# A table read as contiguous runs, its product in four column groups, an earlier first gather, and alternating half-width matmuls

### What does this kernel compute?

```
combined  = embeddings + lora_a @ lora_b * 2.0          # (50257, 192), lora_a is (50257, 16)
col_norms = max(sqrt(sum(combined**2, axis=0)), 1e-8)   # (1, 192)
x = take(combined / col_norms * magnitude, tokens)      # (16, 256, 192)
# layer 0: bi-directional WKV attention (h @ Wk.T, h @ Wv.T, h @ Wr.T), squared-relu mix, 8 experts (top 2)
# layer 1: random-feature attention, GELU MLP, shared and 3 routed gated experts
```

### What does the change do?

The two tables go to separate regions of each buffer, so that a partition's 14 rows arrive as one contiguous run of each. The product with the LoRA rows goes by row number to one of four column groups of 32 (16 of each used), and a separate product of a load's LoRA rows with themselves is added; the norm's last steps are changed to sum the groups. Weight pieces go to other buffers, so the first chunk's gather and embedding product (`opening`, the first three slots of the order) can precede the rest. The remaining rows (tail) and the magnitude are loaded first. `last_channels` takes its five terms in turn, each for both halves.

```diff
-        tab = [b[:, 0:ROWS * CR].rearrange("p (j c) -> p j c", c=CR) for b in (big_a[0], big_b[0], big_a[1], big_b[1])]
-        emb_main = a["embeddings"][0:MAIN * P, :].rearrange("(p n j) d -> n p j d", p=P, j=ROWS)
-        gram = PS[0][0:RANK, 0, 0:CR]
+        tab_e, tab_l = [b[:, 0:NE] for b in bigs], [b[:, NE:NE + NL] for b in bigs]
+        emb_main = a["embeddings"][0:MAIN * P, :].rearrange("(p n j) d -> n p (j d)", p=P, j=ROWS)
+        gram = PS[1][:, 0, 0:C]
+        lora_gram = PS[1][:, 1, 0:P]
-        wpiece = [v[:].rearrange("p a t c -> p (a t c)")[:, 0:PIECE] for v in tok]
+        wpiece = [norm2[:, 0:PIECE], xh2[:].rearrange("p s a b -> p (s a b)").bitcast(F32)[:, 0:PIECE]]
...
+        def opening(stage, first, last):
+            for slot in list(half_pass(None, None, (0, 0)))[first:last]:
+                stage(*slot)
...
# sync engine (loads); opening(stage, 0, 3) now stands ahead of this loop
-                    sp.dma_start(tab[b][:, :, 0:C], emb_main[it * RING + b]).then_inc(table_in[b], 16)
-                    sp.dma_start(tab[b][:, :, C:CR], lora_main[it * RING + b]).then_inc(table_in[b], 16)
+                    sp.dma_start(tab_e[b], emb_main[it * RING + b]).then_inc(table_in[b], 16)
+                    sp.dma_start(tab_l[b], lora_main[it * RING + b]).then_inc(table_in[b], 16)
...
# GpSimd
-            pool.wait_ge(piece_lo, PIECES + 1)
-            all_passes(pool, stage)
+            opening(stage, 0, OPENED)
+            all_passes(pool, stage, OPENED)
...
# TensorE
                     for j in range(ROWS):
-                        last = nc.tensor.matmul(gram, tab[b][:, j, C:CR], tab[b][:, j, :], start=False, stop=False, skip_group_check=True)
+                        q = j % QUADS * (P // QUADS)
+                        nc.tensor.matmul(gram[q:q + RANK], tab_l[b][:, j * RANK:(j + 1) * RANK], tab_e[b][:, j * C:(j + 1) * C],
+                                         start=False, stop=False, skip_group_check=True)
+                    for cols in (slice(0, P), slice(P, NL)):
+                        x = tab_l[b][:, cols]
+                        last = nc.tensor.matmul(lora_gram[0:cols.stop - cols.start, 0:cols.stop - cols.start], x, x,
+                                                start=False, stop=False, skip_group_check=True)
                     last.then_inc(table_mm, 1)
+            pe.wait_ge(const_dve, 4)
+            opening(stage, 0, OPENED)
...
             def last_channels(col, name, bank, s):
-                for b in range(2):
-                    last = by_channel(PS[s][b * C1:(b + 1) * C1, bank, col:col + SEQ], halves(name, P, C), s, b * SEQ, (b + 1) * SEQ)
+                terms = halves(name, P, C)
+                for n, (w, plane, rows) in enumerate(terms):
+                    for b in range(2):
+                        last = nc.tensor.matmul(PS[s][b * C1:(b + 1) * C1, bank, col:col + SEQ], w, xh[s][0:rows, plane, b * SEQ:(b + 1) * SEQ],
+                                                start=(n == 0), stop=(n == len(terms) - 1))
                 return last
```

More of the change, by code:

```diff
@@ L52, in lm_tower @@
     TAIL = V - MAIN * P
-    CR = C + RANK
-    assert LOADS % RING == 0 and 0 < TAIL <= P
+    NE, NL = ROWS * C, ROWS * RANK
+    QUADS = 4
+    assert LOADS % RING == 0 and 0 < TAIL <= P and NL <= 2 * P
     with ExitStack() as ctx:
@@ L95, in lm_tower @@
             COLS[name], at = at, at + n
-        assert at == PIECES * PIECE and PIECES == LOADS // RING and PIECE <= 2 * TILES * C
+        assert at == PIECES * PIECE and PIECES == LOADS // RING and PIECE <= STREAMS * 3 * CHUNK // 2
         proj0 = sb("proj0", [P, 2, HK0 * MF], F16)
@@ L146, in lm_tower @@
         XA = [v[:, 1] for v in tok]
-        wpiece = [v[:].rearrange("p a t c -> p (a t c)")[:, 0:PIECE] for v in tok]
         HV1 = DH + 1
-        norm = [sb(f"norm{s}", [P, TILES * HEADS * HV1]) for s in range(STREAMS)]
+        NW = TILES * HEADS * HV1
+        norm2 = sb("norm2", [P, STREAMS * NW])
+        norm = [norm2[:, s * NW:(s + 1) * NW] for s in range(STREAMS)]
         NX = [n[:, 0:TILES * C].rearrange("p (t c) -> p t c", t=TILES) for n in norm]
-        CV = [n[:].rearrange("p (q e) -> p q e", e=HV1) for n in norm]
+        CV = [n.rearrange("p (q e) -> p q e", e=HV1) for n in norm]
         HV = [sb(f"heads{s}", [P, TILES * HEADS, HV1]) for s in range(STREAMS)]
-        xh = [sb(f"xh{s}", [P, 3, CHUNK], F16) for s in range(STREAMS)]
-        exp_r = [v[:].rearrange("p a b -> p (a b)").bitcast(F32) for v in xh]
+        xh2 = sb("xh2", [P, STREAMS, 3, CHUNK], F16)
+        xh = [xh2[:, s] for s in range(STREAMS)]
+        exp_r = [v.rearrange("p a b -> p (a b)").bitcast(F32) for v in xh]
+        wpiece = [norm2[:, 0:PIECE], xh2[:].rearrange("p s a b -> p (s a b)").bitcast(F32)[:, 0:PIECE]]
         idx = [sb(f"idx{s}", [P, TILES], I32) for s in range(STREAMS)]
@@ L169, in lm_tower @@
         PS = [ctx.enter_context(nc.psum_tensor(f"ps{s}", [P, 4, 512], F32)) for s in range(STREAMS)]
-        loaded, ident_in, mag_in = sem("weights_loaded"), sem("ident_in"), sem("mag_in")
+        loaded, ident_in = sem("weights_loaded"), sem("ident_in")
         proj_set, proj_dve = sem("proj_set"), sem("proj_dve")
@@ L177, in lm_tower @@
         table_in = [sem(f"table_in{b}") for b in range(RING)]
+        tail_in = sem("tail_in")
         table_mm = sem("table_mm")
@@ L261, in half_pass, with all_passes @@
                     yield name, k, *chunk
-        def all_passes(eng, stage):
+        def opening(stage, first, last):
+            for slot in list(half_pass(None, None, (0, 0)))[first:last]:
+                stage(*slot)
+        def all_passes(eng, stage, opened):
             def run(mid, old, new):
@@ L268, in all_passes @@
             end = (PASSES - 1) * UNIT
-            run(None, None, (0, 0))
+            opening(stage, opened, None)
             run((0, 0), None, (1, 0))
@@ L277, in all_passes @@
             run(None, (1, end), None)
+        OPENED = 3
         block = ctx.enter_context(nc.Block())
         projbd = HV[0][:].rearrange("p q e -> p (q e)")[:, 0:HEADS * MF]
-        tab = [b[:, 0:ROWS * CR].rearrange("p (j c) -> p j c", c=CR) for b in (big_a[0], big_b[0], big_a[1], big_b[1])]
-        NSQ = ROWS * C
-        squares = [ws[:, 0:NSQ], ws[:, NSQ:2 * NSQ]]
-        sqsum = ws[:, 2 * NSQ:3 * NSQ]
-        emb_main = a["embeddings"][0:MAIN * P, :].rearrange("(p n j) d -> n p j d", p=P, j=ROWS)
-        lora_main = a["lora_a"][0:MAIN * P, :].rearrange("(p n j) d -> n p j d", p=P, j=ROWS)
-        gram = PS[0][0:RANK, 0, 0:CR]
-        gram_sb = small[0][0:RANK, :, :].rearrange("p a b -> p (a b)")[:, 0:CR]
-        cross = big_a[0][0:RANK, 0:C]
+        bigs = (big_a[0], big_b[0], big_a[1], big_b[1])
+        tab_e, tab_l = [b[:, 0:NE] for b in bigs], [b[:, NE:NE + NL] for b in bigs]
+        tail_e, tail_l = decay_row[0:TAIL].rearrange("p g t -> p (g t)")[:, 0:C], decay_row[0:TAIL].rearrange("p g t -> p (g t)")[:, C:C + RANK]
+        squares = [ws[:, 0:NE], ws[:, NE:2 * NE]]
+        sqsum = ws[:, 2 * NE:3 * NE]
+        emb_main = a["embeddings"][0:MAIN * P, :].rearrange("(p n j) d -> n p (j d)", p=P, j=ROWS)
+        lora_main = a["lora_a"][0:MAIN * P, :].rearrange("(p n j) d -> n p (j d)", p=P, j=ROWS)
+        gram = PS[1][:, 0, 0:C]
+        lora_gram = PS[1][:, 1, 0:P]
+        zeros = CTX[1][:].rearrange("p b j c -> p (b j c)")
+        gram_sb = small[0][:].rearrange("p a b -> p (a b)")[:, 0:C]
+        blocks = small[1][:].rearrange("p a b -> p (a b)")[:, 0:P]
+        block_of = stab[0][:, 0, 0:P // RANK]
+        lora_b8 = H[1][:, 0, :]
+        cross = big_b[0][:, 0:C]
         colsum = big_a[1][:, 0:C]
-        colmag = big_a[1][:, C:2 * C]
         both = [(wo, "WoT"), (ln_cols, "ln_cols"), (ln2_cols, "ln2_cols"), (wu, "wu")]
@@ L303, in lm_tower @@
             (router0_b[:], a["router0_b"]), (experts_b, a["experts_b"]), (b1[:], a["b1"]), (b2, a["b2"]),
-            (router1_b[:], a["router1_b"]), (lora_b[:], a["lora_b"]), (iota8[:], a["iota8"].broadcast_to([P, E0])),
+            (router1_b[:], a["router1_b"]), (lora_b[:], a["lora_b"]), (gscale[:], a["magnitude"].broadcast_to([P, C])), (iota8[:], a["iota8"].broadcast_to([P, E0])),
             (ln1_rows[:, 0, :], a["ln1_g"].broadcast_to([P, C])), (ln1_rows[:, 1, :], a["ln1_b"].broadcast_to([P, C])),
         ]
-        NORM_STEPS = 7 + 4 + 4 + SEGS
+        loads += [(lora_b8[i * RANK:(i + 1) * RANK], a["lora_b"]) for i in range(P // RANK)]
+        NORM_STEPS = 3 + 3 + 4 + 4 + SEGS
         @block.sync
@@ L312, in _ @@
             sp.dma_start(ident[:], a["ident"]).then_inc(ident_in, 16)
[L313 to L317, removed]
-                    sp.dma_start(tab[b][:, :, 0:C], emb_main[it * RING + b]).then_inc(table_in[b], 16)
-                    sp.dma_start(tab[b][:, :, C:CR], lora_main[it * RING + b]).then_inc(table_in[b], 16)
[L321 to L329, removed]
```

(141 more changed lines are left out.)

### What did one profiled run look like?

The page is one execution under the profiler, slowest core; times in us unless marked ns, Lnnn a source line. Parts: engine busy times, 40 slices in busy tenths (PEclk is TensorE's granted clock), DMA queues, the critical chain, the costliest instruction groups (busy, mean ns, idle before and its releaser), DMA issues.

```text
span 1728.2 us, 19770 instructions
## 1 busy us (share of the span) xinstructions
PE 1334.2 (77%) x7394; PEld 895.8 (52%) x7394; DVE 1053.0 (61%) x2119; ACT 566.7 (33%) x773; POOL 220.4 (13%) x300
## 2 busy tenths in 40 slices
PE   5778732657897689867986699769976997699778
PEld 2334311425564657554756475536653765476645
DVE  2555647277657675767476746784678467746423
ACT  2545431214422342243324232423251415241221
POOL 5000021211021102010201120022002200100000
PEclk9999855776899689968996799779977997699779
DMA  9999700000000000000000000000000000000000
GB/s 229 263 257 266 188 10 0 10 1 0 1 11 10 1 1 11 10 0 1 11 10 1 2 11 10 1 1 11 1 10 0 11 1 10 1 1 1 10 1 10
DMA packets 113501, 59.68 MB, mean 35 GB/s; under 512 B 54907, under 2 KB 110500, under 8 KB 113412
## 3 DMA queue, kind: packets, MB, share of 16 engines
q1 hardware_dynamic: 109076, 52.14, 12.0%
q0 software_dynamic: 4336, 6.36, 1.5%
HBM read 55.34 MB, written 3.15 MB: 34 GB/s over the span
## 4 chain that ended last, share of the span: by engine, by line
PE 53%; DVE 22%; issue 18%; ACT 4%; POOL 2%; DVEq 0%; DMA 0%; POOLq 0%; ACTq 0%
PE ps L1060 19%; PE ps L1066 7%; PE ps L1252 5%; PE ps L1216 5%; PE ps L1142 3%; PE ps L1228 3%; PE ps L1200 2%; DVE ws L784 2%; PE ps L1103 2%; DVE stab L907 2%; DVE tok L889 1%; PE ps L1068 1%; DVE xh L736 1%; ACT xh L489 1%; DVE big_b L807 1%
## 5 line engine op out<-in xcount | busy, mean ns | idle before, releaser
L1060 PE MATMUL ps<-xh,wcat 128*128 128x512 f16 (+1 forms) x1800 | 399.8, 382 | 48.4 <-DVE xh L736 45.3
L1060 PEld LDWEIGHTS ps<-xh,wcat 128*128 128x128 f16 (+1 forms) x1800 | 168.3, 103 | 250.1 <-DVE xh L736 51.7
L1103 PE MATMUL ps<-ident,norm 128*64 128x128 f32 (+1 forms) x384 | 69.3, 339 | 166.3 <-DVE norm L688 94.0
L590 ACT ACTIVATE big_a<-ps 128x512 f32<-128x512 f32 x96 | 57.3, 597 | 340.5 <-PE ps L1060 340.4
L1066 PE MATMUL ps<-wcat,xh 128*128 128x384 f16 (+3 forms) x1120 | 151.3, 274 | 13.1 <-DVE xh L736 9.1
L377 POOL TENSOR_TENSOR rstd<-rstd,half 128x4 f32<-128x4 f32 x64 | 69.5, 1086 | 699.6 <-DVE rstd L684 696.6
L1103 PEld LDWEIGHTS ps<-ident,norm 128*64 128x64 f32 (+1 forms) x384 | 51.8, 155 | 180.9 <-DVE norm L688 99.3
L610 DVE TENSOR_TENSOR ws<-ws 128x2688 f32<-128x2688 f32 x28 | 82.8, 2958 | 96.4 <-ACT ws L455 96.4
L1252 PE MATMUL ps<-down,big_b 128*128 128x192 f32 x768 | 134.9, 328 | 6.6 <-DVE big_b L999 6.6
L1252 PEld LDWEIGHTS ps<-down,big_b 128*128 128x128 f32 x768 | 125.2, 190 | 15.0 <-DVE big_b L999 10.5
L999 DVE TENSOR_TENSOR big_b<-ps,big_a 128x512 f32<-128x512 f32 x96 | 66.4, 691 | 105.0 <-PE ps L1060 98.8
(11 more groups left out here) (216 smaller groups left out, 2114.9 us busy)
## 6 DMA issues: line engine op xcount, KB each, us to landing
big_a<-in_embeddings SPq DMA_DIRECT2D x14, 1344.0 KB, 11.1
big_b<-in_embeddings SPq DMA_DIRECT2D x14, 1344.0 KB, 11.3
tok<-in_wcat SPq DMA_DIRECT2D x7, 494.5 KB, 7.9
tok<-in_wcat SPq DMA_DIRECT2D x14, 247.2 KB, 4.8
out<-tok SPq DMA_DIRECT2D x8, 384.0 KB
big_a<-in_lora_a SPq DMA_DIRECT2D x14, 112.0 KB, 7.3
big_b<-in_lora_a SPq DMA_DIRECT2D x14, 112.0 KB, 7.2
down<-in_down POOLq DMA_DIRECT2D x1, 1152.0 KB, 12.3
```

What stands on the lines that cost most here:

```text
L590: nc.scalar.activation(big_a[s][:, at_:at_ + CHUNK], bank[:, 0, :], ACT.Silu, scale=1.0 / WSCALE).then_inc(*ex_act.step(s))
L1060: last = nc.tensor.matmul(dst, w, xh[s][0:rows, plane, t0:t1], start=(n == 0), stop=(n == len(terms) - 1))
L1103: last = nc.tensor.transpose(bank[0:chans.stop - chans.start, src[part], t * P:(t + 1) * P], NX[s][:, t, chans], ident[:])
```

### How fast was the old version?

| | before |
|---|---|
| time, median of 3 (us) | 1729.69 (1728.92 to 1731.67) |
| the profiled execution's own time (us) | 1729.96 |
| its span in the profile (us) | 1728.2 |
| busy share of the span: TensorE, VectorE, ScalarE, GpSimd | 77%, 61%, 33%, 13% |
| DMA packets, bytes | 113,501, 59.68 MB |
| of these under 512 B, under 2 KB | 54,907, 110,500 |
| table loads: 28 of 1344 KB and 28 of 112 KB, issue to landing (us) | 11.1 to 11.3 and 7.2 to 7.3 |
| weight pieces: 7 of 494.5 KB, 14 of 247.2 KB, issue to landing (us) | 7.9 and 4.8 |

### What did the forecast say?

The prediction took the load stage, until 203 us, to be bound by the DMA engines. From 1729.7 us it subtracted 60 (loads), 12 (early gather) and 4 (half-width matmuls), about 1654 us, range 1628 to 1690.

### What happened to the run time?

Change in run time: -4.0%.

The kernel with the change takes 1661.3 us (median of 4 runs, 1659.67 to 1665.34) against 1730.68 us of the kernel before (4 runs): a ratio of 0.9602, 95% interval 0.958 to 0.9623, faster by some 69 us. The profiled execution took 1659.67 us, with a span of 1657.9 us.

A forecast was written before the change was run, and what follows sets the result against it.

The forecast's parts named there:

- That the stage is bound by the transfers: Load stage, until 203 us: DMA engines busy over 100% at 262 to 265 GB/s, no compute engine full.
- That the 64 B pieces, nearly half of all packets, are what goes: Load stage packets: 54,907 of 113,501 under 512 B; runs of 10,752 B and 896 B replace 768 B and 64 B.
- About 60 us off the loads: Load stage: at an estimated 370 GB/s the transfers take 132 us in place of 195.
- The sum of 48.8 MB: Load stage: the bytes taken to move at an estimated 370 GB/s in 132 us.
- That the column groups must run side by side: TensorE in the load stage: 143 us for 28 loads, plus some 0.8 us a load; below the transfers only if side by side.
- this case at 5.9 us a load and 1684 us: Load stage with TensorE merely serial: 5.9 us a load, saving about 30 us in the stage, 1684 us in all.
- About 12 us from the early gather: Behind the loads: embedding's product ready at 232.1 us, scale at 219.2; fetched during loads, it hides under the column reduction.
- Some 4 us from the half-width matmuls: Narrow K, V and R products: of 11 us that pairing could save, perhaps 4 lie on the path.
- That alternating could save half of the group's 21.6 us: Narrow K, V and R products, 240 matmuls in 21.6 us: in pairs they could save half, 11 us.
- The strongest way to end slower: Load stage: long runs no faster, serial TensorE over 7 us a load; at 8 us, 1743 us; slower given 0.03.

### Why was the prediction right, and the term that was off?

The prediction was 1654 us, within 1628 to 1690 us; 1661.3 us was measured.

**The main cause** of the 69 us is that the table arrives in 20,573 packets in place of 113,501: the load stage was and is bound by the transfers (the DMA engines are busy over 100% of the time in both kernels), its rate rose from 259 to 265 GB/s to 378, and its last add of squares ends at 153.73 us in place of 205.72, 52 us of the 70 between the spans. With both kinds of short pieces put back and all else left, the rate fell to 264 GB/s, the last add ended at 205.11 us, and the kernel took 1710.88 us, some 46 us more by the ratio to the kernel before.

**That the stage is bound by the transfers** (busy over 100% while no compute engine is full) was right, and stayed right after the change: 1.02 of the DMA engines.

**That the 64 B pieces, nearly half of all packets, are what goes** was half of it. The prediction named the table's longer runs as well, but leaned on the LoRA pieces. With LoRA pieces of 64 B alone the kernel took 1689.88 us, with table pieces of 768 B alone 1683.37 us: 23 and 20 us by the ratios, nearly equal. What costs is a packet, by an estimate 10 to 14 ns of an engine: the queue's packets took 60.6 us of 16 engines more with 93,632 more of them. Whether that time goes into moving a packet or into preparing it, no run separates. The Trainium skill, DMA: Bandwidth & Descriptors, section "Why small descriptors are slow (HBM only)", states a fixed overhead for each packet and 32 bytes of metadata for each descriptor. The runs agree that a packet has a price of its own. The Trainium skill, DMA: Bandwidth & Descriptors, section "Specifications", gives 512 B or more as the size for line rate. The runs differ, since pieces of 768 B still cost 20 us here, at 317 GB/s in place of 378.

**About 60 us off the loads** was the term that was mis-sized; 52 were measured. The rate was close (378 GB/s against the estimated 370), but that was luck: the windows of this stage in the kernel before show 259 to 265, and the prediction says itself that no row shows how far the rate rises. The sum of 48.8 MB held only the table and the weight pieces. The GpSimd queue's weight loads share the engines in the stage: by the page's slices after, some 52.5 MB move in it (303, 369, 380 and 215 GB/s, 41.4 us each). The 3.7 MB left out, which the 195 us of the stage before did include, take 10 us at 378 GB/s; that they explain the 8 us too much is worked out, not tested.

**That the column groups must run side by side** for TensorE to stay below the transfers was right as a condition, but priced too high. With all products in one group a load's 28 records took 4.72 us instead of 1.48 (both at a granted clock of 1.00), TensorE had no gap, and the norm waited 6.65 us for its last product; the kernel took 1671.71 us, some 6 us more by the ratio, which is not clear of the noise. The prediction had priced this case at 5.9 us a load and 1684 us, 30 more than its forecast; it was 5.24 us a load, as the 28 records with 192 columns in place of 208 cost 4.72 and not 5.09 us and the LoRA product 0.52 and not 0.8 us. The Trainium skill, TensorE: Matmul & The Clock Gate, section "Part 3: Packing small matmuls — row/col tiling", has separate column groups run concurrently, 2.38 times as fast for three. The traces agree, 4.72 against 1.48 us being 3.2 times for four.

**About 12 us from the early gather** was right in size (13.1 us), but its cause was only half named. With the gather put back behind the loads the add waited 6.26 us for it. The rest, by the two traces, was GpSimd's wait for the norm's first steps ahead of the magnitude's load, which the change also moves; that part is argued and was not tested alone. In time the put-back gather could not be told apart (1668.71 us, ratio 0.9612 against 0.9602).

**Some 4 us from the half-width matmuls** was about right: with the old order alone the kernel took 1668.92 us, 6 us more by the ratio, and its trace has 1178.5 us from the first store to the last, like the kernel before, where the kernels with the alternation have 1172.0 to 1175.2. That alternating could save half of the group's 21.6 us was wrong: it went to 18.2. The old order overlapped already: its ten half-width matmuls took 0.87 us where five of twice the columns took 1.25 us, and the new order brought 0.74 us.

**The strongest way to end slower**, long runs that move no faster under a TensorE that takes over 7 us a load one group at a time, was refuted on both counts: the rate rose to 295 GB/s or more in every run that kept long runs of at least one kind, and one group alone took 5.24 us a load.

### What carries over to other kernels?

In a stage bound by DMA, count the packets as well as the bytes: here pieces of 768 B cost nearly as much as pieces of 64 B, and separate regions of the buffer for the two tables turned both kinds into long runs. Before pricing such a stage, sum the bytes of all queues in it. Then look for the next bound: here TensorE would have been busy without a gap at the new rate, and the product's four column groups brought it to 22 to 24 us of 40.

### What had not been expected of the hardware

Where TensorE got faster and waited more, its clock fell: the granted clock of the load stage went from 0.91 to 0.96 down to 0.76 to 0.80. In the kernel after, 28 records took 1.48 us at 84.12 us, and 2.75 us at 99.13 us after TensorE had waited 5.36 us for a transfer; the granted clock of these two stretches was 1.00 and 0.50, its 2.4 and its 1.2 GHz level. Their windows (busy us and records of TensorE, its weight loads, VectorE, ScalarE and GpSimd, then granted clock, DMA share, GB/s):

```profile
84.00:86.20 2.20, 2.18 (x34) 1.29 (x32) 2.17 (x1) 2.02 (x1) 0.00 (x0) 1.00 1.00 413
99.10:102.00 2.90, 2.87 (x29) 1.33 (x30) 1.47 (x3) 2.44 (x1) 0.00 (x0) 0.50 1.02 419
```

In the run with all products in one column group, where TensorE never waited, the granted clock was 1.00. The lower clock can have cost little here: the DMA engines stayed busy (1.02 of their time), and 2.75 us and the LoRA product of 1.12 us are still within the 3.9 us that a load's 1.49 MB take at 378 GB/s.

Alternating two half-width column groups gave far less than four narrow ones: 240 matmuls went from 21.6 to 18.2 us, 1.2 times, while the 28 records of a load went from 4.72 to 1.48 us. Part of the reason is that the old order of the half-width matmuls already took less than their columns would: 0.87 us for ten, where five of twice the columns took 1.25 us.
